# The end of an attention and FFN kernel: last attention rows kept in SBUF, ScalarE evicting the turned layernorm, last layernorm read from PSUM

## The edit

The tail list keeps only A and Y. The second half of the last window's turned rows is evicted to SBUF, into a weight tile that is no longer used (wvb[0]), with no store and load. X and F of tiles 30 and 31 leave the psF tiles: TensorE turns all 1024 columns into psS[0], ScalarE copies them to SBUF in one instruction, TensorE makes both halves of F in psS[1] (tile 30) or psS[0] (tile 31), and VectorE takes the statistics and the last sum straight from PSUM.

```diff
         self.tail = [("A", NG // 8 - 1), ("Y", n0, 0), ("Y", n0, 1), ("Y", n0 + 1, 0),
-                     ("Y", n0 + 1, 1), ("X", n0, 0), ("X", n0, 1), ("F", n0, 0), ("F", n0, 1),
-                     ("X", n0 + 1, 0), ("X", n0 + 1, 1), ("F", n0 + 1, 0), ("F", n0 + 1, 1)]
+                     ("Y", n0 + 1, 1)]
...
+        for n in (NIT - 2, NIT - 1):
+            self.dve[-1].extend([("Ta", n), ("Tb", n)])
+            self.pool[-1].append(("rs", "Ta", n))
+            self.sp[-1].append(("out", n))
...
+    last = [lnx2, lnb[0]]
...
             elif g[0] == "Y":
                 _, n, half = g
-                if lo == 0:
+                src, q0 = aot[n % 2], 0
+                if n >= NIT - 2:
+                    src, q0 = wvb[0], (n % 2) * D
+                    if lo == 0:
+                        e.wait_ge(f_ev, tt.at[("A", NG // 8 - 1)] + 1)
+                elif lo == 0:
...
         for g in tt.tail:
             group(g, 0, tt.parts(g))
+        for k in range(2):
+            n = NIT - 2 + k
+            e.wait_ge(ln2_b, n + 1)
+            if k:
+                e.wait_ge(t_xe, 1)
+            for dc in range(NDC):
+                m = e.matmul(psS[0][:, dc * 128:(dc + 1) * 128], lnb[2][:, dc * 128:(dc + 1) * 128],
+                             idn[:], start=(dc % 4 == 0), stop=True, skip_group_check=True)
+            m.then_inc(t_x, 1)
+            e.wait_ge(t_xe, k + 1)
+            for i in range(NDC):
+                for half in range(2):
+                    m = e.matmul(psS[1 - k][:, half * 512:(half + 1) * 512],
+                                 last[k][:, i * 128:(i + 1) * 128],
+                                 wft[:, i * D + half * 512:i * D + (half + 1) * 512],
+                                 start=(i == 0), stop=(i == NDC - 1))
+            m.then_inc(t_f, 1)
...
+        for k in range(2):
+            e.wait_ge(t_x, k + 1)
+            e.activation(last[k][:], psS[0][:, :], AF.Copy).then_inc(t_xe, 1)
...
+                u, sub, _ = tt.step(8 * g[1])
+                if 8 * g[1] >= NGL and sub:
+                    fc = u % NFC
+                    op = e.tensor_copy(wvb[0][:].rearrange("p (t c) -> p t c", t=2)
+                                       [:, :, fc * 128:(fc + 1) * 128],
+                                       ps[:, 0:w].rearrange("p (t c) -> p t c", t=2))
...
+                elif it[0] == "Ta":
+                    n = it[1]
+                    k = n - (NIT - 2)
+                    e.wait_ge(t_f, k + 1)
+                    stats(famf[n % 2], psS[1 - k])
+                    moments(famf[n % 2])
+                elif it[0] == "Tb":
+                    n = it[1]
+                    f, x = famf[n % 2], xt[n % 2]
+                    e.wait_ge(r_rdy, tt.rs_at[("Ta", n)] + 1)
+                    own.tick(e.tensor_scalar(f["nb"], f["mean"], f["rstd"],
+                                             famy[n % 2]["nb"], ALU.mult, ALU.subtract))
+                    own.wait()
+                    own.tick(e.tensor_scalar(x[:], x[:], f["nb"], None, ALU.subtract))
+                    own.wait()
+                    e.scalar_tensor_tensor(x[:], psS[1 - (n - (NIT - 2))][:, :], f["rstd"], x[:],
+                                           ALU.mult, ALU.add).then_inc(o_rdy, 1)
```

More of the change, by code:

```diff
@@ L195, in services @@
     def services(self):
-        self.dve = [[] for _ in range(NG + len(self.tail))]
-        self.sp = [[] for _ in range(NG + len(self.tail))]
-        self.pool = [[] for _ in range(NG + len(self.tail))]
+        self.dve = [[] for _ in range(NG + len(self.tail) + 1)]
+        self.sp = [[] for _ in range(NG + len(self.tail) + 1)]
+        self.pool = [[] for _ in range(NG + len(self.tail) + 1)]
         self.wq_order = [(b, w, fc) for b in range(NB) for w in (0, 2, 3) for fc in range(NFC)]
@@ L252, in after @@
                 self.dve[s].append(("ev", g))
-                put(s + 1 if s < NG else s, ("ob", g[1]))
                 u, sub, _ = self.step(8 * g[1])
-                if u % NFC == NFC - 1:
+                if not (8 * g[1] >= NGL and sub):
+                    put(s + 1 if s < NG else s, ("ob", g[1]))
+                if u % NFC == NFC - 1 and not (8 * g[1] >= NGL and sub):
                     n = u // NFC * 4 + (2 * sub if 8 * g[1] >= NGL else 0)
@@ L400, in build_nc @@
     ld_ao = [sem(f"ld_ao{j}") for j in range(2)]
+    t_x, t_xe, t_f = sem("t_x"), sem("t_xe"), sem("t_f")
     ln2_b, o_rdy = sem("ln2_b"), sem("o_rdy")
@@ L425, in sync_program @@
         e.dma_start(bub[:], bass.AP(bu_d.tensor, 0, [[0, 128], [1, D]])).then_inc(ld_bu, 16)
-        for s in range(NG + len(tt.tail)):
+        for s in range(NG + len(tt.tail) + 1):
             for it in tt.sp[s]:
@@ L610, in group @@
                 for i in range(lo, hi):
-                    m = e.matmul(ps[:, :], aot[n % 2][:, i * 128:(i + 1) * 128],
+                    m = e.matmul(ps[:, :], src[:, q0 + i * 128:q0 + (i + 1) * 128],
                                  wut[:, i * D + half * 512:i * D + (half + 1) * 512],
@@ L742, in evict @@
                 w = 128 * tt.parts(g)
-                if k >= 2:
-                    e.wait_ge(st_ob[k % 2], 16 * (k // 2))
-                op = e.tensor_copy(obt[k % 2][:, 0:w], ps[:, 0:w])
+                u, sub, _ = tt.step(8 * g[1])
[4 more added lines that the diff above has]
+                                       ps[:, 0:w].rearrange("p (t c) -> p t c", t=2))
+                else:
+                    if k >= 2:
+                        e.wait_ge(st_ob[k % 2], 16 * (k // 2))
+                    op = e.tensor_copy(obt[k % 2][:, 0:w], ps[:, 0:w])
             elif g[0] == "X":
@@ L902, in dve_program @@
                     e.wait_ge(r_rdy, tt.rs_at[("Yd", n)] + 1)
-                    if n:
+                    if n == NIT - 1:
+                        e.wait_ge(t_x, 1)
+                    elif n:
                         e.wait_ge(f_mm, tt.at[("X", n - 1, 1)] + 1)
@@ L994, in pool_program @@
                     k = tt.rs_at[(it[1], it[2])]
-                    f = {"La": fam1, "Yb": famy, "Yd": famx, "Fb": famf}[it[1]][it[2] % 2]
+                    f = {"La": fam1, "Yb": famy, "Yd": famx, "Fb": famf, "Ta": famf}[it[1]][it[2] % 2]
                     e.wait_ge(v_rdy, 2 * NTC + k + 1)
```

## What the kernel has to compute

```python
def attn(x, Wk, Wq, Wv, Wu, bu):          # 16 heads of 64
    keys, queries, values = x @ triu(Wk).T, x @ tril(Wq).T, x @ Wv.T
    att = softmax(einsum('bqhs,bkhs->bhqk', queries, keys) / 8)
    return einsum('bhqk,bkhs->bqhs', att, values).reshape(b, t, e) @ Wu.T + bu

def ffn(x, weight, disha):
    pooled = x.reshape(*x.shape[:-1], 16, 64).sum(axis=-2)
    return x @ weight.T + pooled @ disha

# x: (16, 2048, 1024) f32
x = x + layernorm(attn(layernorm(x)))
x = x + layernorm(ffn(layernorm(x)))
```

## Where the time went without the edit

| what | value |
|---|---|
| median of 3 runs | 1501.33 us (1491.6 to 1535.23) |
| the profiled execution's own time | 1494.9 us |
| its span on the slowest core | 1493.3 us |
| TensorE matmuls, busy | 1282.7 us (86%) |
| ScalarE, busy | 1042.0 us (70%) |
| VectorE, busy | 768.9 us (51%) |
| mean granted TensorE clock, share of full | 0.951 |

### One profiled run, no edit

One profiled execution on the slowest core, in us unless ns is written; L12 is line 12 of the kernel. 1 busy time (PEld: TensorE's weight loads), 2 busy tenths in 40 slices (PEclk: granted clock), 3 DMA queues, 4 the chain that ended last, 5 costly groups with the idle time before them and its releaser, 6 DMA issues.

```text
span 1493.3 us, 42492 instructions; the slowest of 8 cores (1485.8 to 1493.3 us)
## 1 busy us (share of the span) xinstructions
PE 1282.7 (86%) x15680; PEld 654.6 (44%) x15680; DVE 768.9 (51%) x1555; ACT 1042.0 (70%) x1073; POOL 121.9 (8%) x237
## 2 busy tenths in 40 slices
PE   3589999898999898899998998899999998888843
PEld 1355555443444344444554455444444444443311
DVE  3423343466656666565444554545545554556644
ACT  4346668986888688787654555699889888786700
POOL 2111100010011000000000000000000000000000
PEclk9789999999999899899999999999999999999976
DMA  7434532422242223522221111031213212021110
GB/s 207 93 36 58 76 52 39 100 67 72 81 125 65 86 73 96 127 66 57 67 51 34 46 19 34 25 83 41 58 40 79 48 45 81 21 69 45 61 49 28
DMA packets 89875, 97.16 MB, mean 65 GB/s; under 512 B 55632, under 2 KB 70992, under 8 KB 89680
## 3 DMA queue, kind: packets, MB, share of 16 engines
q1 hardware_dynamic: 77008, 76.63, 17.4%
q0 software_dynamic: 12672, 17.83, 9.1%
HBM read 82.90 MB, written 29.36 MB: 75 GB/s over the span
## 4 chain that ended last, share of the span: by engine, by line
PE 70%; DVE 12%; issue 8%; ACT 5%; DMA 3%; POOL 1%; DVEq 1%; ACTq 0%; POOLq 0%; SPq 0%
PE psO L532 19%; PE psS L503 17%; PE psF L584 8%; PE psF L620 7%; PE psF L611 7%; ACT pt L687 5%; PE psF L561 4%; PE psF L572 4%; DVE yt L764 1%; PE psF L603 1%; DVE ft L770 1%; DVE lnx L752 1%; DVE kfm L725 1%; DVE ff L917 1%; DMA yt<-x 1%
## 5 line engine op out<-in xcount | busy, mean ns | idle before, releaser
L687 ACT ACTIVATE pt<-psS 128x1024 bf16<-128x1024 f32 x1024 | 1006.4, 1027 | 338.1 <-PE psS L506 312.9
L532 PE MATMUL psO<-vp,pt 128*128 128x65 bf16 x8192 | 441.0, 197 | 1.0 <-issue 0.5
L503 PE MATMUL psS<-qf,kfm 64*128 64x256 bf16 x2048 | 403.7, 278 | 12.0 <-ACT pt L687 11.1
L532 PEld LDWEIGHTS psO<-vp,pt 128*128 128x128 bf16 x8192 | 315.6, 99 | 223.0 <-issue 222.5
L506 PE MATMUL psS<-qf,kfm 64*128 64x256 bf16 x2048 | 405.2, 279 | 1.0 <-issue 1.0
L503 PEld LDWEIGHTS psS<-qf,kfm 64*128 64x128 bf16 x2048 | 115.4, 94 | 313.6 <-issue 303.7
L620 PE MATMUL psF<-wft,lnx 128*128 128x512 bf16 x512 | 167.3, 400 | 24.4 <-DVE lnx L752 17.9
L611 PE MATMUL psF<-wut,aot 128*128 128x512 bf16 x512 | 165.0, 393 | 25.7 <-DMA aot<-o_b 12.8
L584 PE MATMUL psF<-wvb,lnxt 128*128 128x256 bf16 x1024 | 132.3, 275 | 3.4 <-DVE kfm L725 1.7
L506 PEld LDWEIGHTS psS<-qf,kfm 64*128 64x128 bf16 x2048 | 114.0, 94 | 1.5 <-issue 1.3
L572 PE MATMUL psF<-lnxt,wqb 128*128 128x512 bf16 x288 | 93.3, 389 | 18.8 <-DVE lnx L752 9.3
(11 more groups left out here) (65 smaller groups left out, 863.2 us busy)
## 6 DMA issues: line engine op xcount, KB each, us to landing
xt<-x SPq DMA_DIRECT2D x60, 512.0 KB, 3.8
out<-xt SPq DMA_DIRECT2D x32, 512.0 KB, 2.7
aot<-o_b SPq DMA_DIRECT2D x32, 256.0 KB, 4.0
o_b<-obt SPq DMA_DIRECT2D x56, 128.0 KB, 1.8
wvb<-wv POOLq DMA_DIRECT2D x8, 512.0 KB, 7.1
ln_b<-lnt SPq DMA_DIRECT2D x16, 256.0 KB, 2.2
lnxt<-ln_b SPq DMA_DIRECT2D x16, 256.0 KB, 5.0
yt<-x SPq DMA_DIRECT2D x4, 512.0 KB, 8.5
```

Source lines behind the costliest of these rows:

```text
L503: e.matmul(ps[:, i * 256:(i + 1) * 256], kfm[0:64, k0:k0 + 128], qf[0:64, q0:q0 + 256], start=(i == 0), stop=True, tile_position=(0, 0), s ...
L532: m = e.matmul(ps[:, c0:c0 + 65], p[:, h * 512 + i * 256 + qb * 128: h * 512 + i * 256 + (qb + 1) * 128], vp[:, v0:v0 + 65], start=(kc == ...
L687: e.activation(pt[s % 4][:, :], psS[s % 2][:, :], AF.Exp, scale=SCALE).then_inc(p_exp, 1)
```

## On the chip

New time over old: 0.9847, so faster.

| | before | after |
|---|---|---|
| median of the runs timed together | 1497.49 us | 1471.67 us |
| span of the profiled execution, slowest core | 1493.3 us (core 2) | 1468.5 us (core 3) |
| last eviction of attention rows begins | 1428.68 us | 1426.88 us |
| from there to the end of the span ("the end stretch") | 64.6 us | 41.6 us |
| mean granted TensorE clock, slowest core | 0.951 | 0.956 |

The ratio of after to before is 0.9847, with a 95% interval of 0.9811 to 0.9883. It leaves out a run of the kernel before at 1535.23 us, which fell in a slower state of the chip, while the median of 1497.49 us holds it. 23.0 us off a span of 1493.3 us is a ratio of 0.9846: the end stretch holds the whole measured gain.

What follows compares the result with a forecast made beforehand. ScalarE's exponentials and TensorE were taken to bound the kernel up to about 1424 us, then serial waits. Savings of 21.5 to 24.2 us, likeliest 23, gave 1478 us from 1501.3 or 1472 from 1494.9; 1475 us was taken, range 1467 to 1484.

Steps and rivals of the forecast that it cites:

- Point one: Last attention rows kept on chip: output projection starts a quarter of a microsecond after their eviction, 9.6 us saved.
- Point two: Tile 30's FFN matmuls, then tile 31's, start earlier as ScalarE copies the turned layernorm: 11.7 to 14.4 us saved.
- The copy: ScalarE's single copy of 1024 columns of turned layernorm, taken at the 1.03 us of an exponential.
- the clock of tile 31's matmuls: Last tile's FFN matmuls: about 3.5 us at full clock or 6.2 us at half, leaning to full.
- the other bound of that term: Last tile's FFN matmuls at half clock: 6.2 us, ending at 1471.2 us, 11.7 us saved.
- Reading the statistics from PSUM: Last tiles' end: two statistics replace a copy and a statistic, 0.2 us saved.
- The rival forecast: Whole kernel: mean granted clock 0.92 adds about 43 us to matmuls, time near 1515 us; slower by over 2%: 0.02.

## Review

### Why the prediction was right, and where a term was mis-sized

The cause of the gain: two waits went off the serial end of the kernel. From the last eviction of attention rows to the end of the span the slowest core took 64.6 us before and 41.6 us after, and these 23.0 us are the measured ratio of 0.9847. The first wait was the output projection's, for attention rows that went out to DRAM and came back; the second was that of the FFN matmuls, for a copy that stood behind other work in VectorE's order. With the attention rows kept in SBUF alone, the stretch took 54.5 us; with all of the change but that, 51.4 us. The two savings, 10.1 and 13.2 us, add up.

- Point one said that the output projection would start a quarter of a microsecond after the eviction of the last attention rows has ended, 9.6 us earlier. It starts 0.14 us after it, and the piece shrank from 10.27 to 0.56 us. The 32 matmuls nearly kept their duration (9.76 and 9.52 us): in both kernels the clock had fallen to half when they began (granted 0.50), and it rose to full midway.
- Point two said that the turned layernorm of tile 30 was evicted late because VectorE first did all its work for tile 31. This held, and the cause is the place in VectorE's order. With VectorE copying again at the old place, though in one instruction of 1.22 us, the stretch went back to 54.0 us, and the turned rows lay ready for 8.3 us; with VectorE copying at an early place it was 42.1 us. Giving the copies to ScalarE rather than to an early place on VectorE is therefore worth about half a microsecond as measured, and about 2 us where tile 31's matmuls ran at the full clock under either engine (40.1 against 42.1 us); the rest is order. The Trainium skill says in "PSUM — Partial Sum Buffer", section "Engine vs sequencer instructions", that the queues of ScalarE, VectorE and GpSimdE are strictly first in, first out. The trace of the late copy on VectorE agrees: those 8.3 us passed in VectorE work that did not concern the turned rows.
- The copy was taken as 1.03 us, from the exponentials of the same shape, and took 1.02.
- The term that was mis-sized is the clock of tile 31's matmuls. The prediction leaned to the full clock (2.4 GHz) and about 3.5 us, because TensorE pauses only briefly before them. They took 5.12 us on the slowest core (4.98 to 6.60 over the eight): there the first seven ran at half clock (1.2 GHz). In the kernel after, by stretches of the slowest core (us, busy time of PE, PEld, DVE, ACT and POOL, then the granted clock as a share, DMA share, GB/s):

```profile
1450.00:1451.00 1.00, 0.29 (x2) 0.00 (x0) 0.71 (x1) 0.00 (x0) 0.11 (x1) 1.00 0.00 0
1451.00:1452.00 1.00, 0.61 (x8) 0.46 (x8) 1.00 (x3) 0.00 (x0) 0.00 (x0) 1.00 0.00 0
1452.00:1453.20 1.20, 0.00 (x0) 0.00 (x0) 0.67 (x3) 1.02 (x1) 0.18 (x1) 0.88 0.00 0
1453.20:1454.00 0.80, 0.77 (x2) 0.28 (x3) 0.27 (x1) 0.00 (x0) 0.37 (x1) 0.50 0.00 0
...
1455.00:1456.00 1.00, 1.00 (x4) 0.33 (x3) 1.00 (x1) 0.00 (x0) 0.00 (x0) 0.50 0.00 0
1456.00:1457.00 1.00, 1.00 (x5) 0.44 (x4) 0.20 (x1) 0.00 (x0) 0.00 (x0) 0.84 0.00 0
```

  The clock fell near the end of ScalarE's copy and rose again 3 us into the matmuls. With four matmuls whose result nobody reads put into that pause, the clock stayed full and the 16 matmuls took 3.61 us on all eight cores, with an end stretch of 40.1 us. The fall cost 1.5 us, which the predicted saving of 21.5 to 24.2 us covered. The reason given for the full clock, a short pause, did not hold, and the other bound of that term was not a half clock throughout: 6.2 us is what tile 31's matmuls took in the kernel before, where the clock rose to full for the last microsecond. By the full clock the terms add up to 24.2 us; the "likeliest" 23 us lay between the bounds, and that 23.0 us came out is in part luck. The Trainium skill says in "TensorE: Matmul & The Clock Gate", section "What's actually happening", that the array's clock is gated by how busy TensorE has been of late. Filling the pause agrees with it.
- Reading the statistics from PSUM was put at 0.2 us. From VectorE's first work on the second half of tile 31's FFN result (in the kernel after, on the whole of it) to the end of its last instruction 5.38 us became 5.19.
- The time came out at 1471.67 us against the 1475 us forecast. The 3.3 us lie in the time that the saving was taken from and not in the saving: the forecast stood midway between a sum from a median of 1501.3 us and one from the profiled execution's 1494.9 us, and the second gives 1472 us.

The rival forecast, a lower granted clock over the whole kernel that would eat the gain, did not happen: the mean was 0.951 before and 0.956 after on the slowest cores. The 1.8 us by which the end stretch began earlier is no result of the change: the cores of one execution scatter by more, 1421.7 to 1428.7 us before, and the medians of the eight cores are 1423.5 and 1423.4 us. The median time fell by 25.8 us, more than the 23.0 us in the trace, as the median before holds the run at 1535.23 us; at 1497.49 us the ratio's interval runs from 17.5 to 28.3 us.

### What to carry to other kernels

At the end of a kernel, where no engine is full, follow the chain of waits and ask of each hand-over why it comes so late: an instruction that became ready long before it ran stands behind other work in its engine's order, and moving it in that order can be worth nearly as much as giving it to an idle engine (here the place was worth 11.9 us between VectorE's late and early copy, part of it by the clock: tile 31's matmuls took 6.31 and 3.61 us; the engine was worth 0.5 to 2 us). A round trip through DRAM is paid in full where nothing else is left to run, 9.7 us here, and 2.9 us of that was the rows' store waiting behind other transfers in the same queue. When two waits lie one after the other on a serial chain, their savings can be added term by term, and here the trace of before was enough to size them, but for TensorE's clock in the matmuls between, which was worth 1.5 us.

### What the runs showed of the hardware that was not expected

- TensorE's clock fell although no pause was long: 1.07 us before the eight transposes of tile 31 and 1.26 us after them. In the kernel with VectorE copying at the early place the pauses were longer, 1.21 and 1.48 us, and the clock stayed full; tile 31's matmuls took 3.61 us on all eight cores. In the kernel with VectorE copying late, it stayed full for over 4 us after tile 31's transposes, the last matmuls ahead of a pause of 6.12 us. A pause of a given length thus did not decide by itself whether the clock falls; filling the second one with matmuls kept the clock on all eight cores. What sets the difference between these kernels stays open.
- VectorE's copy of 128x1024 from PSUM to bf16 took 1.22 us against ScalarE's 1.02 us, so that the hand-over through VectorE was 0.2 us longer.
- Tile 30's matmuls speeded up from 6.34 to 4.64 us, by two matmuls with an unread result put ahead of them, without any effect on the end: the end stretch was 41.6 us either way, since tile 31's transposes wait for VectorE's layernorm.
